# A gated recurrence on one core: two state steps in each tick, and the read-out stages moved to earlier ticks

### What does this kernel compute?

```python
def step(S, inp):
    rt, dt, kt, vt, at, bt = inp
    sa = jnp.einsum('bhij,bhj->bhi', S, at)
    S = S * dt[:, :, None, :] + sa[..., None] * bt[:, :, None, :] + vt[..., None] * kt[:, :, None, :]
    y = jnp.einsum('bhij,bhj->bhi', S, rt)
    return (S, y)
...
_, ys = lax.scan(step, S0, (rT, dT, kT, vT, aT, bT))
...
yh = (yh - mu) * lax.rsqrt(var + EPS)
y = (yh.reshape(B_ * T_, C_) * ln_w + ln_b).reshape(B_, T_, C_)
...
y = y + ((rr * kr * time_faaaa).sum(-1, keepdims=True) * vr).reshape(B_, T_, C_)
return y * g @ w_output.T
```

### Which lines change?

Chunks 2t and 2t + 1 of the back group are stepped in tick t, so that the 16 chunks take ticks 0 to 7 instead of 0 to 15. The second step stands behind the third expert place on TensorE and behind the front group's `picked` on VectorE. The read-out moves from tick 16 to 12, the statistics from 17 to 14, the norm from 18 to 15, the turn from 19 to 17, the projection from 20 to 18 and the addition from 21 to 19. `read_state` has one more wait, for the middle group's last use of the bank it writes.

```diff
--- before.py
+++ after.py
@@ -1007,7 +1007,8 @@
 TICKS = 22
 ROUND_TICKS, TURN_TICKS, RT_TICK = 12, (12, 13, 14), 15
 SOLVE_TICKS, SEEN_TICK, OWN_TICKS, MAP_TICKS = (10, 11), 13, (14, 15), (17, 18, 19, 20)
-YS_TICK, STATS_TICK, NORM_TICK, TURN_Y_TICK, OUT_TICK, ADD_TICK = 16, 17, 18, 19, 20, 21
+YS_TICK, STATS_TICK, NORM_TICK, TURN_Y_TICK, OUT_TICK, ADD_TICK = 12, 14, 15, 17, 18, 19
+STATES = 2
 
 
 ET = 256
@@ -1455,6 +1456,8 @@
                         pe.wait_ge(s("st_ready"), (NCH + 1) * (z + 1))
                         if earlier(middles, k):
                             pe.wait_ge(s("rp_ready"), 2 * (middles[0] + 1))
+                        if middles[k] is not None:
+                            pe.wait_ge(s("inv_added"), 8 * (middles[k] + 1))
                         for u in range(G):
                             for i in range(DC):
                                 for q in range(QN):
@@ -1516,8 +1519,8 @@
                         for tick in range(TICKS):
                             expert(k, tick, 0)
                             if z is not None:
-                                if tick < NCH:
-                                    state(k, z, tick)
+                                if tick < NCH // STATES:
+                                    state(k, z, STATES * tick)
                                 if tick == YS_TICK:
                                     read_state(k, z)
                                 if tick == TURN_Y_TICK:
@@ -1533,6 +1536,8 @@
                                 if tick in TURN_TICKS:
                                     turned(k, x, TURN_TICKS.index(tick))
                             expert(k, tick, 2)
+                            if z is not None and tick < NCH // STATES:
+                                state(k, z, STATES * tick + 1)
                             if y is not None:
                                 if tick < 10:
                                     inverse(k, y, tick // 2, tick % 2)
@@ -1826,10 +1831,10 @@
                             if z is not None:
                                 if tick == 0:
                                     first_state(k, z)
-                                if tick < NCH:
+                                if tick < NCH // STATES:
                                     if tick == 0 and y is not None:
                                         prepared(k, y)
-                                    stepped(k, z, tick)
+                                    stepped(k, z, STATES * tick)
                                 if tick == YS_TICK:
                                     summed(k, z)
                                 if tick == STATS_TICK:
@@ -1853,6 +1858,8 @@
                                     elif r:
                                         scaled(k, x, i - 1)
                                     picked(k, x, i, r)
+                            if z is not None and tick < NCH // STATES:
+                                stepped(k, z, STATES * tick + 1)
                             if y is not None:
                                 if 2 <= tick < 10:
                                     added(y, tick // 2, tick % 2)
```

### What did one profiled run look like?

One profiled execution on the slowest core, in us unless ns is written; L12 is line 12 of the kernel. 1 busy time (PEld: TensorE's weight loads), 2 busy tenths in 40 slices (PEclk: granted clock), 3 DMA queues, 4 the chain that ended last, 5 costly groups with the idle time before them and its releaser, 6 DMA issues. The chain is left out here.

```text
span 6331.6 us, 168965 instructions
## 1 busy us (share of the span) xinstructions
PE 5023.4 (79%) x75718; PEld 3346.1 (53%) x75718; DVE 3141.8 (50%) x5955; ACT 2033.7 (32%) x3811; POOL 1005.9 (16%) x890
## 2 busy tenths in 40 slices
PE   7799966488888888639998789898989798989710
PEld 5566644233343333634444667676767676767610
DVE  5545568666666664456665334343434343434222
ACT  2211223245555556105665222222222222222100
POOL 1022323100000000215454000000000000000153
PEclk8899988689999999768998989898989898989755
DMA  2222234544444442732443211111111111111058
GB/s 89 87 70 71 66 117 140 157 102 62 62 63 62 63 62 39 193 108 105 155 166 145 77 61 53 61 53 61 53 61 53 60 53 61 53 60 53 20 108 122
DMA packets 473719, 523.16 MB, mean 83 GB/s; under 512 B 112736, under 2 KB 420896, under 8 KB 466848
## 3 DMA queue, kind: packets, MB, share of 16 engines
q1 hardware_dynamic: 435744, 453.51, 27.2%
q0 software_dynamic: 12288, 33.57, 3.2%
q10 hardware_dynamic: 24960, 25.17, 1.2%
HBM read 284.48 MB, written 226.89 MB: 81 GB/s over the span
## 5 line engine op out<-in xcount | busy, mean ns | idle before, releaser
L2409 DVE TENSOR_REDUCE m_part<-m_banks 128x2 f32<-128x1024 f32 (+3 forms) x768 | 702.8, 952 | 436.1 <-PE m_banks L2310 363.3
L2386 ACT ACTIVATE m_pt<-m_banks 128x512 f32<-128x512 f32 (+3 forms) x1536 | 650.2, 493 | 533.5 <-PE m_banks L2333 279.5
L1590 ACT ACTIVATE q_eht<-q_bank,q_b 128x256 f32<-128x256 f32 x512 | 243.3, 475 | 1157.0 <-PE q_bank L1503 1157.0
L1503 PE MATMUL q_bank<-q_ext,q_w 128*128 128x256 f32 x2048 | 588.7, 412 | 14.9 <-ACT q_eht L1590 12.0
L1510 PE MATMUL q_bank<-q_w,q_eht 128*128 128x256 f32 x2048 | 572.6, 404 | 13.4 <-DVE q_ey L1820 13.1
L2306 PE MATMUL m_banks<-m_kt,m_qt 96*128 96x512 bf16 (+3 forms) x1536 | 402.7, 347 | 206.9 <-DMA m_kt<-s_kt 182.5
L2330 PE MATMUL m_banks<-m_qt,m_kt 99*128 99x512 bf16 (+3 forms) x1536 | 449.1, 351 | 8.2 <-ACT m_pt L2386 4.2
L1503 PEld LDWEIGHTS q_bank<-q_ext,q_w 128*128 128x128 f32 x2048 | 374.1, 198 | 90.9 <-ACT q_eht L1590 21.0
L1510 PEld LDWEIGHTS q_bank<-q_w,q_eht 128*128 128x128 f32 x2048 | 370.0, 194 | 79.8 <-issue 15.6
L2306 PEld LDWEIGHTS m_banks<-m_kt,m_qt 96*128 96x128 bf16 x1536 | 115.7, 102 | 487.3 <-DMA m_kt<-s_kt 209.2
L2346 PE MATMUL m_banks<-m_pt,m_v 128*32 128x512 f32 (+3 forms) x3072 | 351.1, 528 | 0.0
(11 more groups left out here) (388 smaller groups left out, 9463.2 us busy)
## 6 DMA issues: line engine op xcount, KB each, us to landing
s_ch<-r_chn SPq DMA_DIRECT2D x16, 2560.0 KB, 9.5
q_chn<-s_ch SPq DMA_DIRECT2D x80, 512.0 KB, 6.0
m_qt<-s_qt SPq DMA_DIRECT2D x192, 128.0 KB, 7.5
m_kt<-s_kt SPq DMA_DIRECT2D x192, 128.0 KB, 8.1
s_tok<-r_tok SPq DMA_DIRECT2D x16, 1032.0 KB, 5.0
q_tok<-s_tok SPq DMA_DIRECT2D x16, 1032.0 KB, 6.8
s_v<-h_v SPq DMA_DIRECT2D x64, 256.0 KB, 3.2
s_ei<-m_zero ACTq DMA_DIRECT2D x16, 1024.0 KB, 14.6
```

Source lines behind the costliest of these rows:

```text
L1503: mm = pe.matmul(ps[4][:, 0:ET], w1[:, i, f * P:(f + 1) * P], ext[:, i, :], start=i == 0, stop=i == DC - 1)
L1590: act.activation(eht[:, f % 4, :], ps[4][:, 0:ET], ACT.Gelu, bias=b1[:, f:f + 1]).then_inc(s("eht_ready"), 1)
L2386: act.activation(pt[:, g % 4, h, q0:512], ps[:, bank, 0:512 - q0], ACT.Exp).then_inc(s("exp_ready"), 1)
L2409: dve.tensor_reduce(part[:, i, 2 * pair:2 * pair + 2, k], ps[:, bank:bank + 2, 0:wd], AX.X, ALU.max).then_inc(s("unit_read"), 1)
```

### How long did it take before?

| what | before |
|---|---|
| median of 3 runs | 6335.75 us |
| the profiled execution | 6333.28 us, its span 6331.6 us |
| TensorE matmul (PE) busy | 5023.4 us, 79% |
| VectorE (DVE) busy | 3141.8 us, 50% |
| ScalarE (ACT) busy | 2033.7 us, 32% |
| GpSimd (POOL) busy | 1005.9 us, 16% |
| mean granted TensorE clock | 0.869 |
| PE busy in the stretch 4770 to 5070 us | 253.58 of 300 us, granted clock 0.91 |
| DVE busy in that stretch | 116.71 of 300 us |

### What did the forecast say?

TensorE bounds the recurrence where experts run; in a block's last five ticks a TensorE, VectorE and ScalarE chain, then the store. Seven blocks at 8.5 us gain 60 us, less 5 us cost: 6280 us, range 6248 to 6310.

### Faster or slower?

Faster: a run takes 0.84% less time than it did.

| | median | runs | ratio to before, 95% interval |
|---|---|---|---|
| before | 6335.75 us | 5, from 6323.44 to 6347.75 | |
| after | 6280.26 us | 5, from 6276.25 to 6290.77 | 0.9916, 0.9903 to 0.9928 |

What follows compares the result with a forecast made beforehand.

Steps and rivals of the forecast that it cites:

- The end of a block sets the gain: In a block's last five ticks, without experts: addition, store and gated-row wait moved away save 6 us with clock still low.
- 2.5 us a block from a higher clock: At a block's end: projection and maps up to 6 us shorter if the clock stays high; 2.5 us taken.
- Nothing in the first half of a block: In the first half of a block experts fill TensorE, so no gain was added there.
- A cost of 5 us, by VectorE, ahead of the maps: Ticks 0 to 7: the second step waits on VectorE behind the picked copies but just fits; 5 us charged in all.
- The sum: Seven blocks at 8.5 us give 60 us gained, against 5 us charged; 6280 us predicted.
- The rival: Odd ticks: VectorE later, next state product waits 2 us in four ticks of 15 periods; about 6395 us; slower given 0.05.

### Why was the prediction right, and where it was not?

**What the gain is made of.** Four medians give it in parts. Packing two state steps into a tick, with all other stages in their old ticks, took 6366.4 us, 30 us more than before. With read-out, statistics and norm early as well it took 6304.5 us, 62 us less than that. The turn and the projection two ticks earlier changed nothing (6304.3 us), and the residual addition with its store two ticks earlier gave the last 24 us (6280.3 us). So the main cause is that the back group's stages left the ends of the periods, above all the norm, for which TensorE waited, and the addition and store, for which the block waited.

**The end of a block sets the gain: right, and the main cause.** A block has two halves, of 22 ticks each; in the last ticks of each (17 to 20) four maps are made, and the last five ticks of a block hold no expert. There the kernel before waited 3.72 us on TensorE for the gated rows, and it ended the block with an addition and a store behind the last map. The forecast took 6 us a block for these (its sum has 2.1 us for 3.72 less 1.5, which is 2.2). The stretch from the last map to the next block fell from 6.22 to 2.54 us, 3.7 us where 3.9 had been forecast. TensorE's waits between first and last map fell from 1.44 + 3.72 + 2.36 = 7.52 us to 2.36 + 1.44 + 1.44 = 5.24 us, 2.3 us where 2.1 had been forecast. Two runs show both parts. With the addition and its store alone put back to the last tick the kernel took 6304.3 us, so their early place is worth 24 of the 55 us, and the stretch from the last map to the next block was 6.22 us again. With the addition last, turn and projection in their old places as well, but the norm early, it took 6304.5 us, and first to last map was 133.3 us over seven blocks instead of 160.1. Over the seven blocks the ends of the second halves became 61 us shorter (35.1 between the maps, 25.9 behind them); the forecast was 60 us.

**2.5 us a block from a higher clock: the size held, the reason did not.** The projection's 16 products took 5.54 us before and 5.41 us after, where those of a first half take 3.72 us; the granted clock from the first map to the block's end rose only from 0.65 to 0.73 in the mean. What made up most of the term is that the transposes, 1.97 us at the low clock, left the stretch, and stand at 1.04 us in tick 17. The Trainium skill, "TensorE: Matmul & The Clock Gate", Part 1, states that the clock has two levels only, half and full; the trace agrees, as one projection product takes 379 ns in the median and 796 ns at the longest.

**Nothing in the first half of a block: wrong.** The forecast said that experts fill TensorE there. From the first map to the second half's start it became 21.2 us shorter over seven blocks: the addition left the place between the last map and the copy of the state (16.8 to 8.4 us; with the addition alone put back it was 16.8 us again), and the stretch between the maps lost the transposes and a wait of 0.98 us in each block (147.5 to 134.7 us).

**A cost of 5 us, by VectorE, ahead of the maps: wrong in size and in mechanism.** The forecast was that each second step's addition, behind the picked copies, would just fit. It does fit: in the densest stretch, 4300 to 5900 us, TensorE waited for those additions for 3.1 us in all. But the stretches from the start of a half to its first map cost 33 us, 18 us without the moved transposes, and this is the difference of a larger cost and a gain, neither of which is in the forecast's sum. With two steps a tick and all else unmoved these stretches took 40 us more than before (1875.1 against 1835.0 us over seven blocks). It shows as pauses on TensorE that end with no engine's work, and as a lower clock: from the start of the second halves to tick 13 the granted clock fell from 0.98 to 0.94. With read-out, statistics and norm early as well they took 1837.5 us, 38 us less: in the kernel before a pause of up to 3.0 us stood in the read-out of each second half, 14.0 us in all, with a low clock behind it, and after the change there is none between tick 13 and the first map. With four double steps in ticks 8 to 11 instead of eight in ticks 0 to 7 the kernel took 6260.6 us, 20 us less than after the change. Whether the place or the number of the double steps did this, no run separates.

**The sum: luck in part.** The forecast, 60 - 5 = 55 us, met the measured 55 us (interval 46 to 61) because two wrong terms nearly cancelled: 21 us of gain in the first halves were not counted, and neither were 28 us of cost ahead of the maps (15 of them the moved transposes). The stretches of the changed blocks add up to 49 us; the profiled pair of 54 us also holds 7.4 us from ahead of them, which no changed stage explains, and 2.4 us lost behind them. Sums of such stretches can differ by 15 us between two traces where nothing in them was changed.

**The rival** was a state chain that waits for VectorE in the odd ticks, 6395 us. It would have shown as waits of the state products for the step additions, and there were next to none (3.2 us in the seven blocks). Its price counted 15 periods with picked copies, where 14 have a front group.

**The pauses without a releaser.** They follow the instruction packets. Between 3720 and 5900 us the six traces have 572 pauses of over 0.5 us on TensorE for which the profile names no releaser. By the packets' times in the same traces, 562 of them end 1.2 to 1.7 us after the landing of a 16 KB packet of the instruction queue; of the 375 waits of over 0.5 us that an engine or a data transfer ended, 48 do. In the pause of 2.98 us in the read-out the packet landed at 4631.13, 1.26 us before TensorE went on. The long ones stand beside data transfers: during 73 of the 80 pauses of over 2.6 us the DMA engines were more than half busy with data, while during 427 of the 492 shorter ones they were under a tenth busy. So TensorE waits for its next instructions there, as far as timing can tell. The Trainium skill, "Runtime: NRT & Kernel Launch", Instruction fetch mechanics, states that instructions are fetched in blocks of 16 KiB, which are 256 instructions, mostly hidden. The size agrees with this trace: the profile's page counts 605 instruction packets with 9.91 MB, 16.4 KB each. Hidden they are not here.

**Open.** Why the packing makes more of these fetches late, no run shows. The pauses stand mostly in the runs of small products, 32 by 32 and 64 by 64, where most instructions pass in a microsecond, and they shift with the packing.

### What carries over to other kernels?

Look at the last wait of each block that ends with a barrier: an addition and a store there cost 3.7 us each time, while two ticks earlier they hid behind work that had to be done anyway. When a serial chain is packed to get there, count the packing as a cost of its own (30 us here) and pack no more than is needed: four double steps in later ticks took 20 us less than eight in the first ones, though no run tells number from place. A long run of small products and a large load at the same time is a place to look for pauses of the instruction stream. Read a sum that comes out right by its stretches too, since errors of 20 us can cancel.

### What did the runs show of the hardware?

TensorE paused for 138 us (kernel before) to 171 us (after) in the seven blocks' ticks 0 to 13 with no engine or transfer that the profile could name as releaser, up to 5.0 us at once in the kernel after; with four double steps instead of eight, and the same products, it was 144 us, 6.6 us of which are a wait at one block's start. Of the pauses over 0.5 us in all six traces, 562 of 572 ended 1.2 to 1.7 us after a 16 KB instruction packet had landed, and 73 of the 80 longest, over 2.6 us, stood beside data transfers that kept the DMA engines more than half busy.

In ticks 0 to 13 of the second halves more pauses went with a lower clock: it was 0.94 with 91 us of pauses, 0.98 with 63 us and 0.97 with 60 us. In the first halves it was not so: 0.91 with 80 us after the change and 0.89 with 75 us before.
